# An attention and mixture-of-experts layer: GpSimd's full-size passes moved to TensorE, VectorE, ScalarE and accumulating transfers, later two batches reordered

### What is the reference?

```python
def _L0_xattn_ref(h, adj_raw, Wq, Wk, gamma_raw):          # h = ctx_512 (4, 512, 128), adj_raw = layernorm(x)
    ...
    sim = jnp.einsum('bhnd,bhmd->bnm', Q, K) / (jnp.sqrt(jnp.float32(d)) * H)
    k = max(1, int(n * TOP_K_RATIO))
    threshold = jax.lax.top_k(sim, k)[0][:, :, -1:]
    A_learned = jax.nn.sigmoid(sim) * (sim >= threshold).astype(sim.dtype)
    A_learned = (A_learned + jnp.swapaxes(A_learned, -1, -2)) * 0.5
    gamma = jax.nn.sigmoid(gamma_raw)
    return (1.0 - gamma) * adj_raw + gamma * A_learned
def _L0_ffn_ref(x, ...):                                   # 16 experts, 2 per token, 256 places each, D = 512, I = 352
    ...
    h = (jax.nn.silu(g) * u).astype(xt.dtype)
    out = jnp.einsum('eci,edi->ecd', h, W2)
    y_pairs = out[e, posc] * (w.reshape(-1) * valid)[:, None]
    ...
    shared = (gs * us).astype(xt.dtype) @ Ws2.T
    return (y + shared).astype(x.dtype).reshape(shape)
x = x + _L0_xattn_ref(ctx_512, _layernorm(x, axis=-1), ...)      # x: (4, 512, 512) float32
x = x + _L0_ffn_ref(_layernorm(x, axis=-1), ...)
```

### What does the change do?

GpSimd no longer scales the sigmoid, no longer scales x, no longer adds adj to x, no longer writes the normed rows, no longer adds x to the shared expert's rows, and no longer splits the first expert's weights. ScalarE takes Sigmoid in place of Tanh. TensorE turns adj by a product with an identity scaled by half of gamma and adds adj itself in the same bank by one more product per tile. VectorE's residual multiplies x by base_mul and adds the bank in one instruction. ScalarE writes the normed rows and adds base_add as the bias of the shared result. x after attention is stored to the output, and the shared expert's rows are added to it by an accumulating transfer that GpSimd issues. VectorE splits the first expert's weights. The orders of batches 2 and 3, of the gates and of the slot table are changed on all engines.

```diff
@@ -356,23 +361,16 @@
                 sp.dma_start(xn_rows[N * b:N * b + N, :].rearrange("(j p) d -> p j d", p=P),
                              xn[b][:, :, :]).then_inc(xn_stored, 16)
-            def store_shared(n):
-                sp.wait_ge(y_added, HALVES * (n + 1))
-                sp.dma_start(out_rows[CAP * n:CAP * n + CAP, :].rearrange("(a p) d -> p a d", p=P),
-                             y_sb[n % 2][:, :, :]).then_inc(stored[n % 2], 16)
-            store_rows(0)
-            store_rows(1)
-            store_shared(0)
-            store_shared(1)
-            store_rows(2)
-            store_rows(3)
-            for n in range(2, SHARED - 3):
-                store_shared(n)
+            def store_residual(b):
+                sp.wait_ge(x1_stats, b + 1)
+                sp.dma_start(out_rows[N * b:N * b + N, :].rearrange("(j p) d -> p j d", p=P),
+                             x_sb[b][:, :, :]).then_inc(x1_stored[b], 16)
+            for b in range(B):
+                store_residual(b)
+                store_rows(b)
             load_w13(sp, W1T[1], W3T[1], w_split, 0)
             load_w2(sp, W2T[1], w_split, 0)
-            for n in range(SHARED - 3, SHARED):
-                store_shared(n)
...
@@ -422,12 +420,15 @@
             def turn_adjacency(b, tiles=range(NT)):
+                if b == 0:
+                    pe.wait_ge(ident_g_ready, 1)
                 pe.wait_ge(adj_ready, NT * (b + 1))
                 for i in tiles:
                     dst, done = take(("adjT", b, i))
+                    nc.tensor.matmul(dst[:, :], ident_g[:, :], adj[b % 2][:, i, :], start=True, stop=False)
                     for j in range(NT):
-                        last = nc.tensor.transpose(dst[:, j * P:(j + 1) * P], adj[b % 2][:, j, i * P:(i + 1) * P],
-                                                   ident[:, :])
+                        last = nc.tensor.matmul(dst[:, j * P:(j + 1) * P], adj[b % 2][:, j, i * P:(i + 1) * P],
+                                                ident_g[:, :], start=False, stop=j == NT - 1)
                     last.then_inc(done, 1)
...
@@ -589,40 +589,32 @@
             turn_logits(1)
             gate_up(2, 0, 1, range(2, MI))
             down(2, 1)
-            gate_up(3, 1, 1, range(1))
-            turn_adjacency(2, (0, 1))
-            gate_up(3, 1, 1, range(1, 2))
-            turn_adjacency(2, (2, 3))
-            gate_up(3, 1, 1, range(2, MI))
-            turn_adjacency(3, (0, 1))
+            turn_adjacency(2)
+            turn_adjacency(3)
+            batch_rows(2)
+            gate_up(3, 1, 1)
+            batch_rows(3)
+            gate(2)
+            gate(3)
+            turn_logits(2)
+            turn_logits(3)
             down(3, 1)
-            turn_adjacency(3, (2, 3))
-            batch_rows(2)
-            gate(2)
-            gate_up(4, 0, 1, range(1))
-            turn_logits(2)
-            batch_rows(3)
-            gate_up(4, 0, 1, range(1, 2))
-            gate(3)
-            gate_up(4, 0, 1, range(2, MI))
-            turn_logits(3)
             places(0)
+            gate_up(4, 2, 1)
+            slot_table(0)
+            slot_table(1)
             down(4, 1)
-            gate_up(5, 1, 1, range(1))
-            slot_table(0)
-            gate_up(5, 1, 1, range(1, 2))
-            slot_table(1)
-            gate_up(5, 1, 1, range(2, MI))
+            gate_up(5, 3, 1, range(1))
+            places(1)
+            gate_up(5, 3, 1, range(1, MI))
             spare_tokens()
             down(5, 1)
-            gate_up(6, 2, 1, range(1))
-            places(1)
-            gate_up(6, 2, 1, range(1, MI))
+            slot_table(2)
+            gate_up(6, 0, 1, range(1))
+            slot_table(3)
+            gate_up(6, 0, 1, range(1, MI))
             down(6, 1)
-            slot_table(2)
-            gate_up(7, 3, 1, range(1))
-            slot_table(3)
-            gate_up(7, 3, 1, range(1, MI))
+            gate_up(7, 1, 1)
             down(7, 1)
             expert_rows(SHARED, 0, 1)
             with pe.Fori(0, E // 2 - 1) as i:
...
@@ -655,13 +647,23 @@
                     nc.scalar.activation(sim[b][:, j, :], src[:, :], ACT.Copy).then_inc(sim_ready, 1)
                     free_after(free)
-            def tanhs(b):
+            def normed(b):
+                act.wait_ge(norm_ready, b + 1)
+                if b == 2:
+                    act.wait_ge(xn_stored, 16 * GROUP)
+                for j in range(NT):
+                    nc.scalar.activation(xn[b][:, j, :], x_sb[b][:, j, :], ACT.Identity,
+                                         scale=norm_mul[b % GROUP][:, j:j + 1],
+                                         bias=norm_add[b % GROUP][:, j:j + 1]).then_inc(xn_ready, 1)
+            def sigmoids(b):
                 if b >= GROUP:
-                    act.wait_ge(adj_added, NT * (b - 1))
                     act.wait_ge(x1_stats, b - 1)
                 act.wait_ge(sim_ready, NT * (b + 1))
-                nc.scalar.activation(adj[b % 2][:, :, :], sim[b][:, :, :], ACT.Tanh, scale=0.5).then_inc(tanh_ready, 1)
+                nc.scalar.activation(adj[b % 2][:, :, :], sim[b][:, :, :], ACT.Sigmoid).then_inc(sig_ready, 1)
             def free_after(free):
...
@@ -700,7 +702,9 @@
                     if n >= 2:
                         act.wait_ge(stored[n % 2], 16 * (n // 2))
-                    nc.scalar.activation(y_sb[n % 2][:, a, :], y_bank[a][:, :], ACT.Copy).then_inc(y_copied, 1)
+                    j = HALVES * (n % 2) + a
+                    nc.scalar.activation(y_sb[n % 2][:, a, :], y_bank[a][:, :], ACT.Identity,
+                                         bias=base_add[:, n // 2, j:j + 1]).then_inc(y_copied, 1)
             def row_sums(b, k, tiles=range(NT)):
...
@@ -796,7 +799,13 @@
             attention(3)
             row_sums(2, 0)
             row_sums(2, 1)
+            row_sums(3, 0)
+            row_sums(3, 1)
+            sigmoids(2)
+            normed(0)
             batch_rows_high(0, range(NT))
+            normed(1)
+            sigmoids(3)
             count(1, 0)
             logits_turned(0)
...
@@ -836,27 +841,28 @@
             softplus_part(slice(0, Q))
             result(2)
             roots(0, slice(0, Q))
+            normed(2)
+            batch_rows_high(2, range(NT))
+            normed(3)
             hidden_values(3, 0)
             hidden_values(3, 1)
             hidden_high(3, 0)
             hidden_values(3, 2)
             hidden_high(3, 1)
+            batch_rows_high(3, range(NT))
             hidden_high(3, 2)
-            result(3)
-            batch_rows_high(2, range(NT))
             logits_turned(2)
-            batch_rows_high(3, range(NT))
-            hidden_values(4, 0)
             logits_kept(2)
-            hidden_values(4, 1)
-            hidden_high(4, 0)
             logits_turned(3)
-            hidden_values(4, 2)
-            hidden_high(4, 1)
             logits_kept(3)
             softplus_part(slice(Q, TILES))
+            result(3)
             roots(1, slice(Q, TILES))
-            hidden_high(4, 2)
+            for m in range(MI):
+                hidden_values(4, m)
+                if m:
+                    hidden_high(4, m - 1)
+            hidden_high(4, MI - 1)
             act.wait_ge(x1_stats, B)
             act.wait_ge(xn_stored, 16 * B)
...
@@ -1163,9 +1169,12 @@
                     return nc.vector.bn_stats(bn[:, j, :], x_sb[b][:, j, :])
                 for j in range(NT):
-                    dve.wait_ge(adj_added, NT * b + j + 1)
+                    if j == 0:
+                        dve.wait_ge(base_ready, b // GROUP + 1)
                     src, free = given(("adjT", b, j))
-                    nc.vector.tensor_tensor(x_sb[b][:, j, :], x_sb[b][:, j, :], src[:, :], ALU.add).then_inc(free, 1)
+                    nc.vector.scalar_tensor_tensor(out=x_sb[b][:, j, :], in0=x_sb[b][:, j, :],
+                                                   scalar=base_mul[:, b, j:j + 1], in1=src[:, :],
+                                                   op0=ALU.mult, op1=ALU.add).then_inc(free, 1)
                     if j:
                         behind(j - 1)
                 aggregate(behind(NT - 1), mv_y[b % GROUP], bn, x1_stats)
...
@@ -1322,16 +1331,18 @@
             mark_slots(0)
             scores(1)
             mark_slots(1)
+            rank(1, Q, TILES)
+            choose(Q, TILES)
             dve.wait_ge(xn_stored, 16 * B)
             for a in range(HALVES):
                 spare_slots(a)
-            rank(1, Q, TILES)
-            choose(Q, TILES)
-            spares()
             find_slots(1, Q, TILES)
             mark_slots(2)
             mark_slots(3)
+            spares()
             slot_tokens()
+            for k in range(3):
+                weight_low(k, 0, k + 1)
             def slot_rows_low(n, r):
...
@@ -1419,58 +1430,41 @@
                 pool.wait_ge(sim_stats, g + 1)
```

(174 more changed lines are left out.)

16 lines of the change are left out of this document (3 added, 13 removed).

### Where does the old version spend its time?

How to read it: one execution, slowest core, us unless ns; L and a number is a source line. 1 busy time by engine, 2 the same in 40 slices (tenths; PEclk the granted TensorE clock), 3 DMA queues, 4 the chain that set the end, 5 groups by cost and what they waited for, 6 DMA issues and landing times.

```text
span 499.4 us, 7816 instructions
## 1 busy us (share of the span) xinstructions
PE 401.3 (80%) x2696; PEld 349.7 (70%) x2696; DVE 318.7 (64%) x646; ACT 263.6 (53%) x499; POOL 280.0 (56%) x244
## 2 busy tenths in 40 slices
PE   6700362798984888969997899999999999999992
PEld 2200122587773776859895899999999999999991
DVE  0389969898984967499520466666666666666630
ACT  3499762177663332533323466666666666666631
POOL 2104996694689784253766255555555555666322
PEclk9955595598995998979999799999999999999997
DMA  7700005042010006002142568888888988888633
GB/s 248 275 1 0 0 2 199 1 154 106 12 43 0 2 11 230 14 8 95 59 143 62 171 177 237 247 248 250 247 252 253 250 253 229 239 238 229 148 43 43
DMA packets 26700, 67.68 MB, mean 136 GB/s; under 512 B 3281, under 2 KB 3537, under 8 KB 26673
## 3 DMA queue, kind: packets, MB, share of 16 engines
q1 hardware_dynamic: 19504, 50.58, 29.9%
q0 software_dynamic: 7168, 16.78, 17.0%
HBM read 50.57 MB, written 16.78 MB: 135 GB/s over the span
## 4 chain that ended last, share of the span: by engine, by line
PE 66%; DVE 13%; ACT 8%; POOL 5%; issue 4%; DMA 1%; POOLq 0%; DVEq 0%; SPq 0%; ACTq 0%
PE gu_bank L446 12%; PE gu_bank L448 12%; PE gu_bank L447 12%; PE y_bank L446 6%; PE y_bank L447 6%; PE y_bank L448 6%; ACT signs L722 4%; PE bank_t L435 4%; DVE adj L1146 3%; PE bank_t L420 2%; POOL hidden_lo L1481 2%; PE bank_t L501 1%; ACT signs L711 1%; POOL x_sb L1444 1%; DVE x_sb L1168 1%
## 5 line engine op out<-in xcount | busy, mean ns | idle before, releaser
L446 PE MATMUL gu_bank<-xT_hi,w_hi 128*128 128x256 f32 (+1 forms) x576 | 162.9, 283 | 1.4 <-DVE xT_lo L1277 1.4
L448 PE MATMUL gu_bank<-xT_hi,w_lo 128*128 128x256 f32 (+1 forms) x576 | 161.7, 281 | 0.0
L447 PE MATMUL gu_bank<-xT_lo,w_hi 128*128 128x256 f32 (+1 forms) x576 | 161.5, 280 | 0.0
L1521 POOL DMA_INDIRECT out<-y_sb,slot_token x32 | 68.7, 2148 | 93.6 <-ACT y_sb L914 88.7
L446 PEld LDWEIGHTS gu_bank<-xT_hi,w_hi 128*128 128x128 f32 (+1 forms) x576 | 105.5, 183 | 2.7 <-DVE xT_lo L1277 1.7
L447 PEld LDWEIGHTS gu_bank<-xT_lo,w_hi 128*128 128x128 f32 (+1 forms) x576 | 105.3, 183 | 0.8
L448 PEld LDWEIGHTS gu_bank<-xT_hi,w_lo 128*128 128x128 f32 (+1 forms) x576 | 105.2, 183 | 0.0
L1291 DVE TENSOR_TENSOR w_lo<-w_raw,w_hi 128x1408 fp32r<-128x1408 f32 (+1 forms) x45 | 75.3, 1672 | 43.1 <-ACT w_hi L695 43.1
L446 PE MATMUL y_bank<-w_hi,hidden_hi 128*128 128x512 f32 (+1 forms) x144 | 61.7, 429 | 19.2 <-POOL hidden_lo L1481 19.2
L695 ACT ACTIVATE w_hi<-w_raw 128x1408 fp32r<-128x1408 f32 (+1 forms) x51 | 71.7, 1408 | 0.1
L672 ACT ACTIVATE silu_g<-gu_bank 128x256 f32<-128x256 f32 (+1 forms) x72 | 27.6, 383 | 77.4 <-PE gu_bank L448 76.6
(11 more groups left out here) (164 smaller groups left out, 698.4 us busy)
## 6 DMA issues: line engine op xcount, KB each, us to landing
w_raw<-in_W1T SPq DMA_DIRECT2D x16, 704.0 KB, 5.4
w_raw<-in_W3T SPq DMA_DIRECT2D x16, 704.0 KB, 6.5
w_raw<-in_W2T SPq DMA_DIRECT2D x16, 512.0 KB, 5.0
x_sb<-in_x SPq DMA_DIRECT2D x4, 1024.0 KB, 6.2
xn_rows<-xn SPq DMA_DIRECT2D x4, 1024.0 KB, 5.2
out<-y_sb SPq DMA_DIRECT2D x8, 512.0 KB, 4.0
w_raw<-in_W2T SPq DMA_DIRECT2D x16, 192.0 KB, 5.6
ctx_sb<-in_ctxT SPq DMA_DIRECT2D x4, 256.0 KB, 3.3
```

The costliest lines, as they stand in the source:

```text
L446: nc.tensor.matmul(dst, w[0], v[0], start=first, stop=False)
L447: nc.tensor.matmul(dst, w[0], v[1], start=False, stop=False)
L448: return nc.tensor.matmul(dst, w[1], v[0], start=False, stop=last)
L1521: nc.gpsimd.indirect_dma_start(out=out_rows[:, :], out_offset=bass.IndirectOffsetOnAxis(ap=slot_token[:, at:at + 1], axis=0), in_=y_sb[e % ...
```

### How fast was the old version?

| | before |
|---|---|
| time, median of three | 499.96 us |
| profiled execution | 501.18 us |
| its span | 499.4 us |
| PE busy, PEld busy | 401.3 us, 349.7 us |
| DVE busy | 318.7 us |
| ACT busy | 263.6 us |
| POOL busy | 280.0 us |
| mean granted TensorE clock | 0.895 |
| chain that ended last, by engine | PE 66%, DVE 13%, ACT 8%, POOL 5%, issue 4% |

### What did the forecast say?

Before the TensorE-bound routed experts, a chain from threshold search to the shared expert on TensorE was taken to set the end. Gains 8 + 11 + 2 + 4 less 6 and 3 gave 16 us less, 484 us, range 468 to 498 us.

### What happened to the run time?

Faster: a run takes 2.7% less time than it did.

The changed kernel takes 485.85 us (median of four runs, 485.3 to 487.77) beside 499.02 us for the kernel before (496.92 to 501.3): a ratio of 0.9728, 95% interval 0.9694 to 0.9762. The profiled execution took 487.77 us, its span is 485.7 us. Ratios and their intervals count only runs in the faster of two states, while medians count all runs; four of the 13 runs of the kernel before that are compared with turn_and_base and old_orders were in the slower one.

A forecast was written before the change was run, and what follows sets the result against it.

The forecast's parts named there:

- Masking: VectorE's eight masking passes, without GpSimd's additions beside them, fall from 14.4 us to 6 to 7 us, about 8 us less.
- Waits for hidden values: TensorE's 19.2 us of waits in eight places for GpSimd's hidden_lo, longest 9.6 us, shrink by 11 us.
- TensorE's extra work: Sixteen added 128x512 products at about 737 ns, 12 us in all; 6 us counted among shared-expert products, 3 us in first group.
- Clock and gather: Fewer stalls lift the 0.74 clock of 150 to 175 us, some 4 us; the first gather's 2.4 us wait goes.
- The routed experts: From about 276 us on, bound by TensorE and not touched by the change.
- The other side: Half-clock extra products and fixed ScalarE and GpSimd orders blocking hidden values: about 508 us; slower by over 1% had chance 0.11.
- 8 less 3: First group: 8 us gained by faster masking, less 3 us for TensorE's extra products there.
- 11 less 6, with 2 and 4: After the first group: 11 us of hidden_lo waits, less 6 us extra products, plus 2 us gather and 4 us clock.

The follow-up runs named there:

- turn_and_base: The kernel before, with TensorE turning and adding adj and batch 3's sums and scaling moved ahead of the shared expert; 492.73 us, ratio 0.9887.
- old_orders: The changed kernel with the orders of batches 2 and 3 on TensorE, ScalarE and VectorE as before; 498.7 us, ratio 1.0038.

### Why was the prediction right, and where its steps missed?

The forecast was 484 us, the time 485.85 us. The main cause of the outcome is that GpSimd's large passes no longer run beside VectorE and ahead of the shared expert's hidden values, which puts TensorE 14.6 us ahead by the end of the third down product (149.3 us and not 163.9 us; 2.1 us of this is an earlier start-up in that execution), and that the new orders of batches 2 and 3 keep this lead, although TensorE has more to do. With adj turned and added on TensorE alone, all orders kept, the first gate-and-up product came 8.9 us earlier (7.0 us beyond the start-up, all that the whole change gains there), but the time was 498.8 us. With the passes moved but the old orders of batches 2 and 3, the kernel stood at 149.4 us at the same point; its next stage, up to the first expert, took 120.3 us in place of 110.1 us, and the kernel 498.7 us, a ratio of 1.0038 to before. Some 4.6 us of these 10.2 us come of one gather that stands too early for the old orders; the rest, over 5 us, is what the new orders gain. And 5.1 us of its time are the place of the small tiles (see the routed experts below), so that it took the time of before does not make the moved passes worth nothing.

- **Masking, forecast 8 us less.** The eight passes went from 14.4 to 5.4 us, 9.0 us less, and the reason was right: when GpSimd's splits alone were allowed beside them again, they took 11.2 us and the kernel 490.9 us. VectorE's masking reads two tiles of SBUF, and GpSimd's splits read SBUF too. The Trainium skill, SBUF — State Buffer, "Who interferes with whom", says that a VectorE instruction with two SBUF inputs contends with a GpSimd instruction that reads SBUF; these two times agree with it. What the forecast left out is the end of the threshold, where VectorE's small passes were held up as well: four copies of 32x8 took 3.60 us before and 0.71 us after. Masking so ended 16 us earlier, but the first gate-and-up product came only 9.1 us earlier (7.0 us beyond the start-up), as TensorE turns adj behind the second group's sim products, which end 1.9 us earlier.
- **Waits for hidden values, forecast 11 us less.** They fell from 19.2 to 7.7 us, 11.5 us less. The reason was half right. The longest, 9.6 us, stood behind GpSimd's scaling of batch 3; moved ahead of the shared expert, this pass gave a wait of 8.1 us at the first slab instead, so it is indeed GpSimd's load. But at the fifth down product the wait is one of ScalarE's order: with the old orders this down product is 10.15 us long although GpSimd itself waits 5.59 us for ScalarE there, with the new ones 4.40 us.
- **TensorE's extra work, forecast 6 us in the second group and 3 us in the first.** The term was mis-sized: 737 ns was taken for a product of 128x512, but it is the time of one of its two records (15 records in that row, for eight products), and the turning was left out. Turning by a true product takes 64 records of 128 columns for eight tiles where the transposes were 32. The eight tiles of batches 2 and 3 took TensorE 5.0 us before (four pieces of 1.03, 1.94, 1.03 and 1.04 us) and 14.8 us after (149.09 to 163.89 us): 9.8 us more, not 6, of which the added products are 6.9 us (0.86 us each). In the first group the 3 us are near what the trace shows: the eight tiles follow each other there for 14.4 us, and VectorE's residual waits 3.2 us for them.
- **Clock and gather, forecast 4 and 2 us.** The granted clock from 150 to 175 us rose from 0.74 to 0.93, and from the third down product to the first expert from 0.93 to 0.98. That stage has 5.7 us more of products though the turning adds 9.8 us, which leaves some 4 us for the clock; this is an estimate, no run isolates it. The gap between the last shared down product and the first expert's product went from 5.1 to 2.6 us, as the table is ready earlier.
- **The routed experts, held to be untouched.** This step failed. Their instructions are the same, but the loop's period went from 13.22 to 13.54 us, because the new small tiles moved the turned rows by 192 bytes in each partition. With the small tiles behind the large ones the period was 13.22 us again and the kernel took 479.5 us, a ratio of 0.9607 to before in place of 0.9728: about 6 us below the change as it was made. The last stage of the change lost only 3.1 us, since the first expert's 72 products, 10.95 us before at a granted clock of 0.76, took 8.78 us at 1.00.
- **The other side, 508 us by extra products at half clock and blocked orders.** It did not come: the extra products ran at a granted clock of 1.00 in the first group and 0.97 in the second.

That the sum came so close is partly luck. Beyond the start-up, the first stage gained 7.0 us where the terms for it, 8 less 3, give 5; the two stages behind it gained 7.7 us (5.5 and 2.2) where 11 less 6, with 2 and 4, give 11; and the experts, put at nothing, gave 3.1 us back. In the profiled executions an earlier start-up of 2.1 us hides part of this. What stays open is the share of each moved pass: the scaling of x, the normed rows and the accumulating transfers were not tried one by one. Nor was the kernel with the passes moved, the old orders, the first gather behind slab 7's hidden values and the small tiles behind the large ones, so how much the moved passes are worth without the new orders is not shown.

### What carries over to other kernels?

A lead gained early is worth only what the stages behind it let through: cut the trace at the same pieces of work before and after, and see at which piece the lead is lost. When a transposition becomes a product, count all its records and not only those added. When new small tiles go in front of large ones, look at an unchanged loop's period: here 192 bytes cost about 6 of 485.85 us. And where single executions are compared, take out what differs in their start-up: here 2.1 us of a lead of 9.1 us.

### What did the runs show of the hardware?

- A float32r gate-and-up product took 276 ns or 279 to 282 ns with the same instructions and granted clock (1.00 in the loop), by the place of its moving operand, the turned rows: 8.36 or 8.68 us for 72 of them in the loop. With the turned rows back at their old place the slabs that read them there were fast (median 276 ns), and a slab with the same weights whose rows lie in a buffer that did not move stayed slow (279 to 281 ns). The down products, whose moving operand is the weights at unchanged places, kept 4.37 to 4.41 us in each expert.
- VectorE's passes of a few elements can be held as long as large ones: open_rows, 128x8, took 1.75 us while GpSimd scaled the sigmoid (two passes in 4.77 us), and four copies of 32x8 took 3.60 us while GpSimd ran a split of 3.15 us. With only the sums and the scaling of batch 3 moved, the same passes came just behind the end of that split and took 0.17 and 0.69 us, and the pass ahead of them, step_b, 128x8, begun with the split, took 3.15 us.
